# Mixture-of-experts output: scattering with addition into the output in place of a combining last stage

**Trace summary.** The page is one execution under the profiler, slowest core; times in us unless marked ns, Lnnn a source line. Parts: engine busy times, 40 slices in busy tenths (PEclk is TensorE's granted clock), DMA queues, the critical chain, the costliest instruction groups (busy, mean ns, idle before and its releaser), DMA issues. The chain is left out here.

```text
span 900.1 us, 26847 instructions
## 1 busy us (share of the span) xinstructions
PE 710.9 (79%) x9768; PEld 622.2 (69%) x9769; DVE 590.4 (66%) x1532; ACT 490.7 (55%) x767; POOL 359.9 (40%) x346
## 2 busy tenths in 40 slices
PE   2488875889999994442599999999999999999910
PEld 2255544777888883442598989898989898989910
DVE  4566645778998896779765656565656565554547
ACT  2478844778888884977544444344434344333300
POOL 1122205778888885420233333233323332333200
PEclk8689996999999996555799999999999999999965
DMA  9334445777889870224513122141414111111059
GB/s 298 122 125 135 144 145 149 177 167 148 179 179 186 176 177 1 94 94 147 164 48 125 64 94 88 35 143 39 140 38 140 35 45 44 47 46 40 21 197 362
DMA packets 124575, 107.99 MB, mean 120 GB/s; under 512 B 57741, under 2 KB 112015, under 8 KB 124528
## 3 DMA queue, kind: packets, MB, share of 16 engines
q1 hardware_dynamic: 117712, 89.68, 35.7%
q0 software_dynamic: 6816, 17.71, 6.2%
HBM read 77.73 MB, written 30.54 MB: 120 GB/s over the span
## 5 line engine op out<-in xcount | busy, mean ns | idle before, releaser
L1479 ACT ACTIVATE phase_region<-bank,zero,s_pre 128x512 f32<-128x512 f32 x142 | 110.4, 778 | 220.9 <-PE bank L1412 220.9
L1412 PE MATMUL bank<-phase_region,expert_weights 128*128 128x128 f16 x3408 | 204.8, 220 | 2.7 <-ACT phase_region L1471 1.6
L1434 PE MATMUL bank<-expert_weights,phase_region 128*128 x1704 | 203.8, 278 | 0.3
L1412 PEld LDWEIGHTS bank<-phase_region,expert_weights 128*128 x3408 | 198.7, 98 | 5.1 <-issue 3.1
L1434 PEld LDWEIGHTS bank<-expert_weights,phase_region 128*128 128x128 f16 x1704 | 166.6, 100 | 22.2 <-issue 0.9
L1364 POOL DMA_INDIRECT expert_out<-beside_region,attn_weights x71 | 71.8, 1011 | 267.9 <-DVE beside_region L1493 256.4
L694 POOL TENSOR_TENSOR phase_region<-phase_region 128x1024 f16<-128x1024 f32 x64 | 136.5, 2133 | 35.5 <-ACT phase_region L813 33.8
L1507 DVE TENSOR_SCALAR phase_region<-phase_region,s_hid 128x512 f16<-128x512 f32 x142 | 69.1, 486 | 88.3 <-ACT phase_region L1479 88.0
L1509 DVE SCALAR_TENSOR_TENSOR phase_region<-phase_region,s_hid 128x512 f16<-128x512 f32 x142 | 106.7, 751 | 5.1
L736 DVE TENSOR_REDUCE bank<-bank 128x8 f32<-128x512 f32 x128 | 85.0, 667 | 26.3 <-ACT beside_region L807 17.1
L794 ACT ACTIVATE phase_region<-bank,pbias,s_attn 128x512 f32<-128x512 f32 x128 | 91.4, 759 | 4.1 <-PE bank L851 4.0
(11 more groups left out here) (191 smaller groups left out, 1011.1 us busy)
## 6 DMA issues: line engine op xcount, KB each, us to landing
expert_weights<-in_L_ffn_w_dram SPq DMA_DIRECT2D x32, 1024.0 KB, 6.1
qk_split<-beside_region SPq DMA_DIRECT2D x64, 128.0 KB
phase_region<-qk_split SPq DMA_DIRECT2D x64, 128.0 KB, 3.2
expert_weights<-expert_out SPq DMA_DIRECT2D x8, 1024.0 KB, 13.4
v_split<-beside_region SPq DMA_DIRECT2D x8, 544.0 KB, 3.1
beside_region<-v_split SPq DMA_DIRECT2D x64, 68.0 KB, 4.8
residual<-in_x_dram SPq DMA_DIRECT2D x4, 1024.0 KB, 11.7
expert_weights<-in_ctx_dram SPq DMA_DIRECT2D x4, 1024.0 KB, 12.6
```

What stands on the lines that cost most here:

```text
L1412: last = nc.tensor.matmul(psb[tile.par * NQ + q][:, (f % SQ) * SLOTS:(f % SQ + 1) * SLOTS], w1_tile(e, a, c, f), xT[:, tile.par, 2 * s + c ...
L1434: last = nc.tensor.matmul(psb[4 + tile.par][:, 0:E], hid[:, tile.par, s, f, :], w2_tile(e, a, f), start=(n == 0), stop=(n == len(OUTPUT_TE ...
L1479: nc.scalar.activation(gel[:, q], psb[tile.par * NQ + q][:, :], ACT.Gelu, bias=zero1[:, :], scale=s_pre[:, :]).then_inc(gel_done, 1)
```

**Old kernel.**

| | us |
|---|---|
| median of three runs | 901.84 (900.72 to 905.5) |
| the profiled execution's own time | 901.85 |
| its span in the profile | 900.1 |
| PE busy | 710.9 (79%) |
| DVE busy | 590.4 (66%) |
| ACT busy | 490.7 (55%) |
| POOL busy | 359.9 (40%) |

**Task.**

```python
x = x + xattn(layernorm(x), ctx, ctx, Wq, Wk, Wv, Wo)
y = layernorm(x)
probs = softmax(y @ gate_w)                       # 8 experts
topw, topi = top_k(probs, 2)
topw = topw / topw.sum(axis=-1, keepdims=True)
combine = (one_hot(topi, 8) * topw[..., None]).sum(axis=-2)
for i in range(8):
    h = gelu(y @ w1[i], approximate=False)        # 256 -> 1024
    acc = acc + combine[..., i][..., None] * (h @ w2[i])   # 1024 -> 256
x = x + acc
```

**Patch.** The residual of each group is stored to the output in the gate stage. The two coefficients of each token are stored to DRAM, and a further indirect DMA per unit fetches the 128 coefficients of its slots. VectorE multiplies where it copied, and the scatter adds the rows to the output at row `token`. Each adding scatter waits until the one before has landed, as two units can hold the same token; the first waits for the stores of the residual. `list_out` is the slot's row number shifted right by one. The last stage is gone.

```diff
--- before.py
+++ after.py
@@ -90,7 +90,8 @@
     qkd = nc.dram_tensor("qk_split", (NG, 2, D, 2, 2, HH, G4 * S), F16).ap()
     vd = nc.dram_tensor("v_split", (B, S, 2 * H * VW), F16).ap()
     xs = nc.dram_tensor("x2_split", (T, 2 * E), F16).ap()
-    ys = nc.dram_tensor("expert_out", (2 * T, E), F32).ap()
+    coefd = nc.dram_tensor("slot_coef", (2 * T, 1), F32).ap()
+    out_rows = out.rearrange("b s e -> (b s) e")
 
     ctx = ExitStack()
     with ctx:
@@ -161,6 +162,8 @@
         wt_region = WT[:].rearrange("p s w c n -> p (s w c n)").bitcast(I32)
         list_token, list_row = wt_region[:, 0:NT], wt_region[:, NT:2 * NT]
         iota_i = wt_region[:, 2 * NT:2 * NT + P]
+        list_out = wt_region[:, 2 * NT + P:3 * NT + P]
+        slot_coef = wt_region[:, 3 * NT + P:4 * NT + P].bitcast(F32)
         tmap = sb("tile_map", [1, NT + 1], I32)
         rank_expert = sb("rank_expert", [1, NX], I32)
         norms = sb("square_sums", [P, 3 * NX], F32)
@@ -1068,6 +1071,8 @@
                         sp.wait_ge(xr_split, gr.g + 1)
                         sp.dma_start(xs[bass.ds(gr.g * (G4 * S), G4 * S), :].rearrange("(b p) n -> p b n", p=P),
                                      xrow[gr.par].rearrange("p b s e -> p b (s e)")).then_inc(st_[gr.par], 16)
+                        sp.dma_start(out[bass.ds(gr.g * G4, G4)].rearrange("b s e -> s b e"),
+                                     xres[:, bass.ds(gr.g * G4, G4), :]).then_inc(out_set, 16)
 
                 groups(sp, body)
                 for j in range(2):
@@ -1251,6 +1256,7 @@
                     nc.scalar.activation(w, w, ACT.Square, accum_out=norms[:, 2 * NX + e:2 * NX + e + 1]).then_inc(squared, 1)
             @block.gpsimd
             def _(pool):
+                nc.gpsimd.memset(slot_coef, 0.0).then_inc(coef_zero, 1)
                 pool.wait_ge(w_norm, 1)
                 nc.gpsimd.partition_all_reduce(gmax[:, W1:W2 + 1], absmax[:, W1:W2 + 1], P, bass.bass_isa.ReduceOp.max)\
                     .then_inc(e_gmax, 1)
@@ -1291,10 +1297,11 @@
         aux_at[0] = 0
         xg = [beside(2 * E, F16) for _ in range(XG)]
         ysb = [beside(E, F32) for _ in range(YB)]
-        (g0, g1, g2, g3, t_T, t_cp, h_mm, gel_done, h_hi, h_split, y_mm, y_cp, sc0, sc1, sc2, sc3, mchain, tmap_set) = sems(
+        (g0, g1, g2, g3, t_T, t_cp, h_mm, gel_done, h_hi, h_split, y_mm, y_cp, ssem, mchain, tmap_set,
+         c0, c1, c2, c3, coef_set, coef_st) = sems(
             "g0", "g1", "g2", "g3", "t_T", "t_cp", "h_mm", "gel_done", "h_hi", "h_split", "y_mm", "y_cp",
-            "sc0", "sc1", "sc2", "sc3", "mchain", "tmap_set")
-        gsem, ssem = [g0, g1, g2, g3], [sc0, sc1, sc2, sc3]
+            "ssem", "mchain", "tmap_set", "c0", "c1", "c2", "c3", "coef_set", "coef_st")
+        gsem, csem = [g0, g1, g2, g3], [c0, c1, c2, c3]
         W2_AT = EC * 2 * PIECE
         FH = PIECE // E
 
@@ -1341,6 +1348,8 @@
         with nc.Block() as block:
             @block.sync
             def _(sp):
+                sp.wait_ge(coef_set, 1)
+                sp.dma_start(coefd.rearrange("(b p k) o -> p b (k o)", p=P, k=2), coef[:, :, :]).then_inc(coef_st, 16)
                 for rank in range(2, NX):
                     sp.wait_ge(t_T, TP * (rank - 2) + 2)
                     load_rank(sp, rank)
@@ -1357,23 +1366,39 @@
                         in_offset=bass.IndirectOffsetOnAxis(ap=list_token[:, t:t + 1].bitcast(U32), axis=0))\
                         .then_inc(gsem[t % XG], 16)
 
+                def fetch_coef(t):
+
+                    nc.gpsimd.indirect_dma_start(
+                        out=slot_coef[:, t:t + 1], out_offset=None, in_=coefd[:, :],
+                        in_offset=bass.IndirectOffsetOnAxis(ap=list_row[:, t:t + 1].bitcast(U32), axis=0),
+                        bounds_check=2 * T - 1, oob_is_err=False).then_inc(csem[t % YB], 16)
+
                 def scatter(t):
 
                     pool.wait_ge(y_cp, t + 1)
-                    pool.sem_inc(passed_pool, 1)
+                    if t == 0:
+                        pool.wait_ge(out_set, 16 * NG)
+                    else:
+                        pool.wait_ge(ssem, 16 * t)
                     nc.gpsimd.indirect_dma_start(
-                        out=ys[:, :],
-                        out_offset=bass.IndirectOffsetOnAxis(ap=list_row[:, t:t + 1].bitcast(U32), axis=0),
-                        in_=ysb[t % YB], in_offset=None, bounds_check=2 * T - 1, oob_is_err=False)\
-                        .then_inc(ssem[t % YB], 16)
-
+                        out=out_rows[:, :],
+                        out_offset=bass.IndirectOffsetOnAxis(ap=list_out[:, t:t + 1].bitcast(U32), axis=0),
+                        in_=ysb[t % YB], in_offset=None, bounds_check=T - 1, oob_is_err=False, compute_op=ALU.add)\
+                        .then_inc(ssem, 16)
+
+                pool.wait_ge(coef_zero, 1)
                 for t in range(NT + XG):
                     if t < NT:
                         fetch(t)
+                    if t == XG:
+                        pool.wait_ge(coef_st, 16)
+                        for k in range(XG):
+                            fetch_coef(k)
                     if t >= XG:
                         scatter(t - XG)
-                for r in range(XG):
-                    pool.wait_ge(ssem[r], 16 * len(range(r, NT, XG)))
+                        if t < NT:
+                            fetch_coef(t)
+                pool.wait_ge(ssem, 16 * NT)
 
             @block.tensor
             def _(pe):
@@ -1489,8 +1514,10 @@
                 def y_copy(tile):
                     dve.wait_ge(y_mm, tile.t + 1)
                     if at_least(tile, YB):
-                        dve.wait_ge(ssem[tile.buf], tile.uses * 16)
-                    nc.vector.tensor_copy(ysb[tile.buf], psb[4 + tile.par][:, 0:E]).then_inc(y_cp, 1)
+                        dve.wait_ge(ssem, (tile.t - (YB - 1)) * 16)
+                    dve.wait_ge(csem[tile.buf], tile.uses * 16 + 16)
+                    nc.vector.tensor_scalar(ysb[tile.buf], psb[4 + tile.par][:, 0:E], slot_coef[:, bass.ds(tile.t, 1)], None,
+                                            ALU.mult).then_inc(y_cp, 1)
 
                 def body(tile, chunks):
                     if at_least(tile, 2):
@@ -1527,7 +1554,9 @@
                 wlink(nc.vector.tensor_tensor(s_out[:, :], pw[:, W1:W1 + 1], pw[:, W2:W2 + 1], ALU.mult))
                 wlink(nc.vector.tensor_scalar(s_out[:, :], s_out[:, :], 2.0 ** -20, None, ALU.mult))
                 for k in range(2):
-                    nc.vector.tensor_scalar(coef[:, :, k], ew[:, k, :], s_out[:, :], None, ALU.mult)
+                    last = nc.vector.tensor_scalar(coef[:, :, k], ew[:, k, :], s_out[:, :], None, ALU.mult)
+                last.then_inc(coef_set, 1)
+                nc.vector.tensor_scalar(list_out, list_row, 1, None, ALU.logical_shift_right)
 
                 mlink(nc.vector.tensor_tensor(cmp_, end_unit.unsqueeze(1).broadcast_to([P, NT, NX]),
                                              iotile.unsqueeze(2).broadcast_to([P, NT, NX]), ALU.is_le))
@@ -1543,38 +1572,6 @@
                     dve.sem_inc(wp_split, CHUNKS)
 
                 tiles(dve, body, drain=2, all_split=all_split)
-
-
-        ybuf = WSF[:, 0:B * 2 * E].rearrange("p (b k e) -> p b k e", b=B, k=2)
-        obuf = WSF[:, B * 2 * E:B * 3 * E].rearrange("p (b e) -> p b e", b=B)
-        NC8 = 8
-        BB = B // NC8
-        ysems = sems(*[f"y_ld{n}" for n in range(NC8)])
-        c_one, c_done, out_st = sems("c_one", "c_done", "out_st")
-        with nc.Block() as block:
-            @block.sync
-            def _(sp):
-                for n in range(NC8):
-                    sp.dma_start(ybuf[:, n * BB:(n + 1) * BB].rearrange("p b k e -> p b (k e)"),
-                                 ys.rearrange("(b p k) e -> b p (k e)", p=P, k=2)[n * BB:(n + 1) * BB].rearrange("b p n -> p b n"))\
-                        .then_inc(ysems[n], 16)
-                for n in range(NC8):
-                    sp.wait_ge(c_done, BB * (n + 1))
-                    sp.dma_start(out[n * BB:(n + 1) * BB].rearrange("b s e -> s b e"), obuf[:, n * BB:(n + 1) * BB])\
-                        .then_inc(out_st, 16)
-                sp.wait_ge(out_st, 16 * NC8)
-
-            @block.vector
-            def _(dve):
-                for n in range(NC8):
-                    dve.wait_ge(ysems[n], 16)
-                    for b in range(n * BB, (n + 1) * BB):
-                        nc.vector.scalar_tensor_tensor(obuf[:, b], ybuf[:, b, 0], coef[:, b, 0:1], xres[:, b], ALU.mult, ALU.add)\
-                            .then_inc(c_one, 1)
-                    for b in range(n * BB, (n + 1) * BB):
-                        dve.wait_ge(c_one, b + 1)
-                        nc.vector.scalar_tensor_tensor(obuf[:, b], ybuf[:, b, 1], coef[:, b, 1:2], obuf[:, b], ALU.mult, ALU.add)\
-                            .then_inc(c_done, 1)
 
 
```

(8 more changed lines are left out.)

**After the run.** Change in run time: -3.1%.

| | median, us | lowest to highest | runs |
|---|---|---|---|
| before | 902.7 | 900.72 to 905.5 | 4 |
| after | 875.45 | 874.42 to 877.11 | 4 |

The ratio is 0.9687, with a 95% interval of 0.9657 to 0.9716: the kernel is 27 us faster. A fourth execution of the kernel before is counted here, so its median is 902.7 and no longer 901.84 us. The profiled span went from 900.1 to 872.7 us, by 27.4 us.

A forecast was written before the change was run, and what follows sets the result against it. TensorE was taken to bound the expert stage at 5.75 us a unit. Profile sum: 900.1 - 36.0 + 1.9 + 1.0 + 1.0 = 868.0 us; with the timed median 1.7 us above the profiled span, 870 us, between 864 and 896.

The forecast's parts named there:

- The removed stage: End of the kernel: everything after the last scatter has landed lies wholly on the end path, 36.0 us removed.
- The residual stores: Gate stage: eight added stores of the residual, where DMA queues are lightly filled, allowed 1 us.
- TensorE stays the limit: Expert stage: TensorE at 5.75 us a unit stays slower than the adding scatters at 4.5 us a unit.
- a third GpSimd issue fits: Expert stage: GpSimd issuing three times per unit takes about 3 us of the 5.75 us unit.
- The chain of adding scatters: Expert stage: 3.5 us landing plus up to 1.0 us issue; at the end, 1.9 us waiting and 1 us later landing.
- the 6 us that would have made the chain the limit: Expert stage: additions not overlapping within a DMA, 7.0 us a unit, adding 89 us; slower had chance 0.21 overall.
- the prediction's list of what is added: Whole kernel: residual stores 1 us, a third GpSimd issue that fits, chained scatters 1.9 us waiting plus 1 us landing.

**Why the prediction was right in the whole and wrong in one term.**

The prediction was 870 us, with 864 to 896 us as its range; 875.45 us was measured against 902.7 us before. The main cause of the 27 us is the removal of the last stage, which lay wholly on the path that sets the end. With that stage left out alone, and the residual stored in the gate stage, the kernel took 866.18 us against 902.38 us, 36.2 us less. The largest loss against that gain is the store of the coefficients in pieces of 8 bytes, for which the prediction had no term. Two of its allowances were too large, by 2.6 us together (1.0 us for the residual stores, 1.6 us at the end), and hid part of what was missing; that the sum came within 5.5 us is luck to that extent.

- **The removed stage, predicted as 36.0 us.** Right: 36.2 us.
- **The residual stores, allowed 1 us.** They cost nothing: in the traces it is 35.9 us from the first to the last of the gate stage's eight groups on GpSimd, with them and without.
- **TensorE stays the limit; a third GpSimd issue fits.** Right. With the fetches and the multiplication alone added to the kernel without the last stage, it took 866.52 us, 0.3 us more. In the kernel after, TensorE's two groups have 1.6 and 0.5 us of idle time. GpSimd issues for 3.75 us a unit, not 3, mostly because an adding scatter takes it 1.66 us to issue where a plain one took 1.01 us.
- **The chain of adding scatters, 4.5 us a unit and 2.9 us at the end.** The direction holds; the size at the end was too large. I took a landing of 3.5 us from issue. With the adding scatters alone added, the median was 3.8 us (2.7 to 8.1 us), so the 6 us that would have made the chain the limit, for some 959 us, did not come about. At the end, though, the last landing but one took 2.71 us, and the last two scatters were issued 3.54 us apart, not 4.5 us. Making the scatters plain and unchained, with all else kept, gave 876.23 us, and between the first and the last copy TensorE was without work for 17.2 us in both, so the middle gains nothing without the chain. From the last copy to the end the kernel after needs 6.7 us against 5.4 to 6.1 us in the kernels with plain scatters, 0.6 to 1.3 us more instead of 2.9 us. The Trainium skill, DMA: Bandwidth & Descriptors, section Rules for kernel authors, says that an accumulating DMA reads its destination and writes it later with nothing holding the bytes between, so that one must wait for the earlier DMA's semaphore; that is why the chain is there. No run here lets two additions meet.
- **The step that failed: the prediction's list of what is added had no term for storing the coefficients.** It costs 2.6 to 4.0 us in the traces and 3.0 to 4.6 us between medians. That store writes 32 KB in 4096 pieces of 8 bytes and took 13.8 us. It is issued 0.26 us before the gather of unit 1's rows, and that gather then took 13.5 us where gathers took 2.8 us (median before). TensorE started unit 1 at 446.01 us, 9.7 us after unit 0 instead of 6.3 us, and unit 0 itself 5.4 us after its gather's issue instead of 4.3 us. In all three kernels with this store the granted clock also fell to its lower level (0.50 of full, 1.2 GHz) for a moment around the start of unit 1, where TensorE had stood idle for 2.0 to 2.9 us (1.2 to 2.1 us in the other five); the first 48 matmuls of unit 1 took 4.3 to 5.3 us there and 3.9 us in the five kernels without it. Added alone to the kernel without the last stage, the store gave 869.14 us, 3.0 us more. With the same coefficients stored as 128 runs of 256 bytes the full kernel took 870.88 us, 4.6 us less, unit 0 started 4.4 us after its gather's issue, and first gather to first copy fell from 23.6 to 19.6 us (19.4 before). The Trainium skill, DMA: Bandwidth & Descriptors, section Rules for kernel authors, also says that a non-contiguous last dimension lowers to one descriptor per element and should be rearranged. Here the last dimension is contiguous over two values, and the trace shows one packet for each such run of 8 bytes, not one per element: 4208 packets under 512 bytes in 16 us, where there had been 97.

On the spans the books are: +1.1 us before the first gather, +4.2 us from there to the first copy, +1.9 us in the middle, -34.6 us at the end, together -27.4 us. The +1.1 us were there before anything of the change ran: the first subtraction of the gate stage came at 361.0 us instead of 359.8 us.

What stays open is some 3 us. The kernel with the coefficients in runs of 256 bytes is 4.7 us over the one without the last stage, and the longer end (6.8 against 5.4 us) explains 1.4 us of that, the fetches 0.3 us. The adding scatters alone came out 3.1 us over it, of which the trace shows 0.9 us at the end; but the 95% interval of that run is about 4 us to either side. Part of the rest is not tied to any edit in these runs. Over eight kernels, one profiled execution each, the stretch ahead of the first gather went from 426.3 to 432.3 us, and that difference was already there at the start of the gate stage. The middle, from first to last copy, went from 408.4 to 412.9 us, with the longest in a kernel of plain scatters. In the middle the difference is TensorE's own: here are the stretches before (first) and after (second), with length, PE busy, PEld, DVE, ACT and POOL busy, granted clock, DMA share and GB/s.

```profile
449.20:859.20 410.00, 392.73 (x5264) 367.71 (x5260) 236.35 (x400) 173.07 (x258) 135.68 (x136) 0.98 0.21 68
```

```profile
454.50:866.40 411.90, 394.70 (x5264) 368.28 (x5261) 245.03 (x400) 172.91 (x258) 254.47 (x203) 0.98 0.34 67
```

The same 5264 matmuls are busy for 392.73 and 394.70 us, and TensorE is without work for 17.3 us (410.00 - 392.73) and 17.2 us (411.90 - 394.70). So nothing that the change added makes TensorE wait in the middle. What differs is the clock. With TensorE busy almost without a gap, the granted clock fell to its lower level for short moments: four before (from 569.6, 665.2, 713.0 and 760.8 us) and five after (from 529.1, 576.9, 624.7, 720.3 and 768.0 us). Over the eight traces TensorE's busy time in the middle goes with their number: 391.5 us with three, 392.5 and 392.7 us with four, 394.6 to 394.7 us with five (four kernels), 396.2 us with six, some 1 to 2 us for each. The kernel with the last stage left out had the three, the one with plain scatters the six, and the one with the coefficients in runs of 256 bytes five: that is 3.1 us of busy time between the first and the last of these, about what stays open above. But the kernel with the fetches alone had five as well, and its median was only 0.3 us over that of the kernel without the last stage. Whether a kernel shifts the number of these moments, or it falls by chance from execution to execution, was not settled, as each kernel has one trace.

**What to carry to other kernels.**

A last stage that only loads, weights and adds can move into the stage before it, if the engines that issue and weight have slack per unit there: here 3.75 us of issuing on GpSimd beside 5.5 to 5.8 us of TensorE. When a change adds a small transfer, count its pieces, not its bytes, and look at what is issued right behind it: 32 KB in 4096 pieces held back a gather that TensorE was waiting for. A chain of DMAs that each wait for the last cost only its final link here, where a link (3.5 us at the end) was shorter than a unit of the limiting engine. A difference of 2 or 3 us between two kernels of this length can be the clock's: compare TensorE's busy time over the same matmuls before you look for a cause in the edit.

**What the runs showed of the hardware.**

- An adding indirect DMA of 128 rows of 1 KB keeps GpSimd busy for 1.66 us (1.61 us with the adding scatters alone added) against 1.01 us for a plain one, and lands after a median of 3.8 us (2.7 to 8.1) against 2.5 us for the plain scatters of the kernel before.
- A fetch of 128 values of 4 bytes costs GpSimd as much as a gather of 128 rows of 1 KB (1.02 to 1.10 us against 0.98 to 1.10 us) and lands after a median of 2.4 to 2.5 us.
- A store of 4096 pieces of 8 bytes, issued by SyncE, held back gathers issued by GpSimd, though the two are different queues: with only the store added, three gathers landed after 12.1, 10.8 and 9.8 us, where the median was 2.8 us.
- The granted clock fell to its lower level three to six times in some 410 us of matmuls that ran almost without a gap, and the same 5264 matmuls were busy for 391.5 to 396.2 us.
